# Part of the adjacency product in three float32r products, with six input slots

## The edit

In pairs 1 to 6, the units with numbers 0 to 9 of each block have their first two tiles split. The odd block begins with step 5 and ends with steps 0 to 4, so that its ten such units come right before the ten of the next even block. For a split tile ScalarE copies the turned part of `adj` to float32r (`a_high`), GpSimd subtracts that from the turned part and writes the rest in place as float32r (`a_low`), and L is split once, during pair 0, into `L_high` (ScalarE) and `L_low` (VectorE). TensorE then multiplies high by high, high by rest, and low by high, in place of one float32 product. The slots of `a_in` become six (the places of `x_all` move with them), and seven hooks of the chain move by one or two units.

```diff
--- before.py
+++ after.py
@@ -4,6 +4,7 @@
 from concourse import mybir
 
 F32 = mybir.dt.float32
+F32R = mybir.dt.float32r
 I32 = mybir.dt.int32
 ACT = mybir.ActivationFunctionType
 ALU = mybir.AluOpType
@@ -33,13 +34,23 @@
 PART = ALL_TILES // PARTS
 PART_UNITS = PERIOD // PARTS
 X_PARTS = 8
-IN_SLOTS = 8
+IN_SLOTS = 6
+
+
+
+SPLIT_STEPS = 5
+SPLIT_TILES = 2
+HIGH_SLOTS = 5
+HIGH_AHEAD = 3
+HIGH_L_AT = 23
+EVEN_STEPS = tuple(range(STEPS))
+ODD_STEPS = tuple(range(SPLIT_STEPS, STEPS)) + tuple(range(SPLIT_STEPS))
 X_SLOTS = (IN_SLOTS - 2, IN_SLOTS)
 JUNK_SLOT = IN_SLOTS - 3
 QUADS_OF_SP = (0, 1)
 QUADS_OF_ACT = (2, 3)
 X_OF_BOTH = 2
-FILLED_BY_SP = 4
+FILLED_BY_SP = 2
 FILL_AT = 14
 DMA = 16
 TURNED_EARLY = 4
@@ -48,8 +59,8 @@
 
 
 PAIR_PE = dict(project=1)
-PAIR_ACT = dict(lift=0, v_tanh=4, log=7, tanh=10, store=20)
-PAIR_DVE = dict(sums=7, y=9, squares=10, log_argument=11, m_norm=13, coefs=15, residual=17, variance=18, shift=19)
+PAIR_ACT = dict(lift=0, v_tanh=6, log=9, tanh=12, store=20)
+PAIR_DVE = dict(sums=7, y=10, squares=11, log_argument=12, m_norm=14, coefs=16, residual=18, variance=19, shift=20)
 EVEN_PE, EVEN_ACT, LOAD_X = 17, 16, 21
 LAST_ACT = dict(v_tanh=21, log=23, tanh=25, store=31)
 LAST_DVE = dict(sums=22, y=23, squares=24, log_argument=25, m_norm=27, coefs=28, residual=29, variance=30, shift=31)
@@ -93,12 +104,17 @@
         def next_place():
             return (nc.sbuf_base + 31) // 32 * 32
 
-        a_in = []
+        a_in, a_low = [], []
         for i in range(IN_SLOTS):
             if i == X_SLOTS[0]:
                 x_all = over("x_all", [P, ALL_TILES, D], F32, next_place())
+            a_low.append(over(f"a_low_{i}", [P, GROUPS, STEP_COLS], F32R, next_place()))
             a_in.append(sb(f"a_in_{i}", [P, GROUPS, STEP_COLS]))
+        a_high = sb("a_high", [P, HIGH_SLOTS, SPLIT_TILES, ROWS], F32R)
+        L_at = next_place()
         L = sb("L", [P, ALL_TILES, D])
+        L_low = over("L_low", [P, ALL_TILES, D], F32R, L_at)
+        L_high = sb("L_high", [P, 2 * SPLIT_STEPS * SPLIT_TILES, D], F32R)
         y = sb("y", [P, ALL_TILES, D])
         rows_at = next_place()
         sb("rows_place", [P, PARTS * Numbers.KINDS * PART])
@@ -145,6 +161,8 @@
         L_scaled, L_made = sem("L_scaled"), sem("L_made")
         step_landed = [sem(f"step_landed_{i}") for i in range(IN_SLOTS)]
         unit_turned, unit_multiplied = sem("unit_turned"), sem("unit_multiplied")
+        high_made, low_made, split_multiplied = sem("high_made"), sem("low_made"), sem("split_multiplied")
+        L_high_made, L_low_made = sem("L_high_made"), sem("L_low_made")
         block_copied, block_projected = sem("block_copied"), sem("block_projected")
         sums_taken, y_made, res_made, out_made, stored = (
             sem(n) for n in ("sums_taken", "y_made", "res_made", "out_made", "stored"))
@@ -165,7 +183,15 @@
             if m == 0:
                 step = n // 2
                 return step % 2, 2 * (step // 2) + n % 2
-            return divmod(n, PERIOD)
+            j, i = divmod(n, PERIOD)
+            return j, 2 * (ODD_STEPS if j else EVEN_STEPS)[i // 2] + i % 2
+
+        def is_split(u):
+
+            m, n = divmod(u, PAIR_UNITS)
+            return 0 < m < PAIRS and unit_at(m, n)[1] < 2 * SPLIT_STEPS
+
+        SPLITS = [u for u in range(PAIRS * PAIR_UNITS) if is_split(u)]
 
         def step_at(m, s):
             j, w = unit_at(m, 2 * s)
@@ -175,8 +201,15 @@
 
             return PAIR_UNITS - 2 if b == 0 else PERIOD * (b + 1)
 
-        def place(n):
-            return n // 2 % IN_SLOTS, UNIT_COLS * (n % 2)
+        def place(m, n):
+            return (PAIR_STEPS * m + n // 2) % IN_SLOTS, UNIT_COLS * (n % 2)
+
+        def split_of(w):
+
+            return (slice(UNIT_TILES * w, UNIT_TILES * w + SPLIT_TILES), slice(SPLIT_TILES * w, SPLIT_TILES * (w + 1)))
+
+        def columns_of(at):
+            return slice(at, at + SPLIT_TILES * R)
 
         CHAINS = [(2 * f, 2) for f in range(PAIRS - 1)] + [(BLOCKS - 2, 1), (BLOCKS - 1, 1)]
 
@@ -192,7 +225,7 @@
             return pair_numbers if CHAINS[c][1] == 2 else block_numbers
 
         def load_adj(eng, m, s, quads):
-            slot = s % IN_SLOTS
+            slot = (PAIR_STEPS * m + s) % IN_SLOTS
             j, k = step_at(m, s)
             for q in quads:
                 eng.dma_start(a_in[slot][R * q:R * (q + 1), :, :], adj_v[m, j, k, q]).then_inc(step_landed[slot], DMA)
@@ -249,7 +282,7 @@
             v = nc.vector
 
             def turn(m, n):
-                slot, at = place(n)
+                slot, at = place(m, n)
                 dve.wait_ge(step_landed[slot], QUADS * DMA * ((PAIR_STEPS * m + n // 2) // IN_SLOTS + 1))
                 unit = a_in[slot][:, :, at:at + UNIT_COLS]
                 v.transpose(unit, unit).then_inc(unit_turned, 1)
@@ -339,6 +372,12 @@
                                                   scalar=c_b[:, t % PART:t % PART + 1], in1=L[:, t, :],
                                                   op0=ALU.mult, op1=ALU.add)
                 last.then_inc(L_made, 1)
+
+            def low_L(w):
+                tiles, high = split_of(w)
+                dve.wait_ge(L_high_made, w + 1)
+                v.tensor_tensor(L_low[:, tiles, :], L[:, tiles, :], L_high[:, high, :].bitcast(F32), ALU.subtract)\
+                    .then_inc(L_low_made, 1)
 
             L_step = steps_of(dve, L_s["dve_step"], [0])
 
@@ -501,25 +540,41 @@
                 first.append((TURNED_EARLY + i - 4, lambda i=i: L_rows(i)))
             for i in range(PART_UNITS):
                 first.append((LATE_ROWS + i, lambda i=i: L_rows(PART_UNITS + i)))
+            first += [(PAIR_UNITS - 1, lambda w=w: low_L(w)) for w in range(2 * SPLIT_STEPS)]
             schedule(blocks, first, lambda m: [], chain, PAIR_DVE, LAST_DVE)
 
         @block.scalar
         def _(act):
             a = nc.scalar
 
-            def refills(m, n):
-
-                if n % 2 == 0:
-                    s = n // 2 - 1 + IN_SLOTS
-                    pair, s = m + s // PAIR_STEPS, s % PAIR_STEPS
-                    if pair < PAIRS and (pair, s) >= (0, IN_SLOTS):
-                        act.wait_ge(unit_multiplied, PAIR_UNITS * pair + 2 * (s - IN_SLOTS) + 2)
-                        load_adj(act, pair, s, QUADS_OF_ACT)
+            def refills(u):
+
+                g = u // 2 - 1 + IN_SLOTS
+                if u % 2 == 0 and IN_SLOTS <= g < PAIRS * PAIR_STEPS:
+                    act.wait_ge(unit_multiplied, u)
+                    load_adj(act, *divmod(g, PAIR_STEPS), QUADS_OF_ACT)
+
+            def high(u):
+                h = SPLITS.index(u)
+                slot, at = place(*divmod(u, PAIR_UNITS))
+                act.wait_ge(unit_turned, u + 1)
+                wait(act, split_multiplied, h - HIGH_SLOTS + 1)
+                a.activation(a_high[:, h % HIGH_SLOTS, :, :].rearrange("p i (g r) -> p g i r", r=R),
+                             a_in[slot][:, :, columns_of(at)].rearrange("p g (i r) -> p g i r", r=R), ACT.Copy)\
+                    .then_inc(high_made, 1)
 
             def blocks(m, hooks):
                 for n in range(PAIR_UNITS):
-                    refills(m, n)
+                    u = PAIR_UNITS * m + n
+                    refills(u)
                     run(hooks, n)
+                    if u + HIGH_AHEAD in SPLITS:
+                        high(u + HIGH_AHEAD)
+
+            def high_L(w):
+                tiles, high = split_of(w)
+                act.wait_ge(unit_multiplied, 4 * (w // 2) + w % 2 + 3)
+                a.activation(L_high[:, high, :], L[:, tiles, :], ACT.Copy).then_inc(L_high_made, 1)
 
             def lift_x(g):
                 act.wait_ge(x_turned, g + 1)
@@ -647,6 +702,7 @@
             load_adj(act, 0, X_SLOTS[0] + 1, QUADS_OF_ACT)
             first = list(zip((0, 2, 4), late))
             first += [(6 + w // 2, lambda w=w: scale_L(PART_UNITS + w)) for w in range(PART_UNITS)]
+            first += [(HIGH_L_AT + w // 2, lambda w=w: high_L(w)) for w in range(2 * SPLIT_STEPS)]
             schedule(blocks, first, front, chain, PAIR_ACT, LAST_ACT, lambda: lift_block(BLOCKS - 1))
             act.wait_ge(stored, QUADS * DMA * len(CHAINS))
 
@@ -663,6 +719,14 @@
                     pool.wait_ge(x_in[g // (PERIOD // X_PARTS)], PAIRS // X_PARTS * QUADS * DMA)
                 g_e.tensor_tensor(y[:, tiles, :], x_all[:, tiles, :], x_all[:, tiles, :], ALU.mult)\
                     .then_inc(x_squared, 1)
+            for h, u in enumerate(SPLITS):
+                slot, at = place(*divmod(u, PAIR_UNITS))
+                columns = columns_of(at)
+                turned = a_in[slot][:, :, columns].rearrange("p g (i r) -> p g i r", r=R)
+                rest = a_low[slot][:, :, columns].rearrange("p g (i r) -> p g i r", r=R)
+                rounded = a_high[:, h % HIGH_SLOTS, :, :].rearrange("p i (g r) -> p g i r", r=R)
+                pool.wait_ge(high_made, h + 1)
```

(29 more changed lines are left out.)

## What the kernel has to compute

```python
h = h_add(h_mul(x, embed), embed_bias[None, :])
neigh = exp_map_zero(adj @ log_map_zero(h))
out = h_mul(jnp.concatenate((x, neigh), axis=1), layer)
out = h_add(out, layer_bias[None, :])
return _layernorm(x + out, axis=-1)
```

## Where the time went without the edit

| | before |
|---|---|
| time, median of 3 | 1006.95 us (1006.94 to 1008.06) |
| profiled execution | 1006.71 us, span 1004.9 us |
| PE busy | 950.4 us (95%) |
| PE weight loads | 457.0 us (45%) |
| DVE busy | 829.7 us (83%) |
| ACT busy | 136.1 us (14%) |
| POOL busy | 16.8 us (2%) |
| DMA | 281.89 MB, mean 281 GB/s |

### Profiler output for the unedited kernel

One profiled execution on the slowest core, in us unless ns is written; L12 is line 12 of the kernel. 1 busy time (PEld: TensorE's weight loads), 2 busy tenths in 40 slices (PEclk: granted clock), 3 DMA queues, 4 the chain that ended last, 5 costly groups with the idle time before them and its releaser, 6 DMA issues.

```text
span 1004.9 us, 7956 instructions
## 1 busy us (share of the span) xinstructions
PE 950.4 (95%) x2624; PEld 457.0 (45%) x2624; DVE 829.7 (83%) x1531; ACT 136.1 (14%) x314; POOL 16.8 (2%) x22
## 2 busy tenths in 40 slices
PE   6949999999999999999999999999999999999980
PEld 6813444544444444444444444444444444444440
DVE  4799999499948999399948999399947999399966
ACT  5941300110100010010100010010100010011111
POOL 5000000000000000000000000000000000000000
PEclk9979999999999999999999999999999999999995
DMA  9999999999999999999999999999999999999100
GB/s 206 212 276 337 319 332 313 310 282 321 276 334 308 301 316 301 329 271 314 290 338 316 278 309 300 330 269 321 279 339 323 279 316 298 329 271 323 32 11 11
DMA packets 297273, 281.89 MB, mean 281 GB/s; under 512 B 9872, under 2 KB 297232, under 8 KB 297232
## 3 DMA queue, kind: packets, MB, share of 16 engines
q1 hardware_dynamic: 147008, 142.10, 52.7%
q10 hardware_dynamic: 150224, 139.28, 49.9%
HBM read 277.15 MB, written 4.19 MB: 280 GB/s over the span
## 4 chain that ended last, share of the span: by engine, by line
PE 90%; DVE 8%; ACT 1%; issue 1%; DMA 1%; ACTq 0%; DVEq 0%
PE psum L683 85%; DVE a_in L255 2%; PE psum L728 2%; PE psum L707 1%; PE psum L715 1%; DVE L L338 1%; PE psum L729 1%; PE psum L696 1%; DMA x_all<-x 1%; DVE L_numbers L329 0%; DVE L_numbers L272 0%; DVE L_numbers L270 0%; DVE L_numbers L271 0%; ACT y L603 0%; DVE block_numbers L272 0%
## 5 line engine op out<-in xcount | busy, mean ns | idle before, releaser
L683 PE MATMUL psum<-a_in,L 128*128 128x512 f32 x2048 | 885.3, 594 | 16.4 <-DVE L L338 14.4
L683 PEld LDWEIGHTS psum<-a_in,L 128*128 128x128 f32 x2048 | 388.5, 190 | 500.5 <-issue 475.8
L255 DVE STREAM_TRANSPOSE a_in<-a_in 128x2048 f32<-128x2048 f32 x256 | 573.1, 2285 | 12.5 <-DMA a_in<-adj 10.3
L393 DVE COPY v_numbers<-psum 128x8 f32<-128x8 f32 (+1 forms) x9 | 1.5, 161 | 107.8 <-PE psum L729 107.8
L576 ACT ACTIVATE lifted<-psum 128x512 f32<-128x512 f32 x16 | 9.6, 597 | 440.8 <-issue 431.4
L603 ACT ACTIVATE y<-y,v_numbers 128x128 f32<-128x128 f32 x64 | 25.6, 481 | 116.2 <-PE psum L683 71.9
L728 PE MATMUL psum<-w_v,lifted 128*128 128x129 f32 x128 | 27.7, 306 | 1.2 <-ACT lifted L577 1.2
L728 PEld LDWEIGHTS psum<-w_v,lifted 128*128 128x128 f32 x128 | 20.6, 191 | 9.2 <-issue 6.7
L551 ACT ACT_TABLE_LOAD x12 | 15.4, 1283 | 50.1 <-PE psum L683 38.5
L567 ACT ACTIVATE L<-L,L_numbers 128x128 f32<-128x128 f32 x64 | 18.9, 386 | 11.7 <-DVE L_numbers L376 11.7
L555 ACT ACT_TABLE_LOAD x11 | 14.1, 1283 | 45.5 <-PE psum L683 45.5
(11 more groups left out here) (183 smaller groups left out, 307.7 us busy)
## 6 DMA issues: line engine op xcount, KB each, us to landing
a_in<-adj SPq DMA_DIRECT2D x264, 512.0 KB, 10.0
a_in<-adj ACTq DMA_DIRECT2D x248, 512.0 KB, 12.0
x_rows<-x ACTq DMA_DIRECT2D x32, 128.0 KB, 9.1
x_all<-x SPq DMA_DIRECT2D x28, 128.0 KB, 5.8
out<-y ACTq DMA_DIRECT2D x28, 128.0 KB, 5.5
x_all<-x ACTq DMA_DIRECT2D x4, 128.0 KB, 6.5
out<-y ACTq DMA_DIRECT2D x8, 64.0 KB, 1.8
w_embed<-embed ACTq DMA_DIRECT2D x1, 64.0 KB, 2.7
```

Of the source, the lines that this page charges most:

```text
L255: v.transpose(unit, unit).then_inc(unit_turned, 1)
L683: last = t_e.matmul(bank, L[:, UNIT_TILES * w + i, :], a_in[slot][:, :, at + R * i:at + R * (i + 1)], start=w == 0 and i == 0, stop=w == P ...
```

## A guess before measuring

TensorE was taken to set the pace: 1006.95 - 51.6 = 955.4 us if nothing else binds. Transfers limited to about 320 GB/s would save only 32 us; something between was expected, so 968 us, range 951 to 990.

## On the chip

The edit cost 4.0% of the run time.

The changed kernel takes 1048.52 us (1046.07 to 1062.48, 4 runs) against 1006.95 us, a ratio of 1.0401 with a 95% interval of 1.0386 to 1.0416: it is slower by 4%. The profiled execution took 1049.65 us, with a span of 1047.9 us.

The account below looks back on a forecast made before the run.

Parts of the forecast that it names:

- TensorE's gain: Split tiles on TensorE: three float32r products, 645 ns, replace 860 ns, removing 215 ns on each of 240 tiles, 51.6 us.
- GpSimd as the danger: GpSimd's subtract: about 2.1 us expected; at 4 us or more, split units last 4.0 us, total about 1,074 us; slower 0.11.
- The transfers: Loads of about 34.6 MB a pair must rise from 305 to 330 GB/s; at only about 320, 32 us is saved.
- ScalarE "mostly idle": ScalarE's float32r copies: near 1.1 us each, on an engine taken to be mostly idle.
- VectorE's slack: VectorE idles 107.8 us before the sums, some 12 us a pair, so a 113.4 us pair can shrink by 8.6 us.
- Six slots: Two slots fewer for adj: less in store when transfers are slow, and a few us less in the opening pair.

## Looking back

### Why the prediction was wrong

**TensorE's gain: right, and closer in sum than in its terms.** Forecast was that three float32r products replace a float32 product of 860 ns at some 215 ns each. A split unit (two tiles split, two whole) takes 3.10 us against 3.44 in the run whose transfers were halved, so a split tile costs about (3.10 - 1.72) / 2 = 690 ns, or 230 ns a product: 15 ns more each than estimated, and 170 ns saved a tile instead of 215. The Trainium skill, in "FP8 and Floating Point Precision", section "TensorE Precision Notes", says that true FP32 takes 4 passes through the array; the 860 ns of a tile, 3.7 times the 230 ns of a float32r product, agree with that. With 280 tiles rather than the 240 that were counted, the gain to be had was 7 x 6.7 = 47 us, close to the forecast 51.6; the two errors offset each other, which is luck. The fastest run, with halved transfers, took 973.8 us against 1008.3 of the kernel before run beside it, 34.5 us less.

**GpSimd as the danger: wrong.** The strongest way to slower was to be a subtract of 4 us or more. It takes 2.38 us, less than a split unit, and leaving all of them out gave nothing (1058.5 us against 1048.5). It does hold VectorE up, which the forecast did not have: a 128x8 step that takes 167 ns took up to 2,394 ns while a subtract ran. The Trainium skill, "SBUF — State Buffer", section "SBUF: two separate sides", describes this as a lock that a VectorE instruction with two SBUF inputs and a GpSimd instruction that reads SBUF take in turn; the trace agrees, with 2,394 ns for the step beside 2,378 for the subtract. VectorE was busy for 896.0 us with the subtracts and 835.9 without, yet this was not what set the end.

**The transfers: the step that failed.** The forecast saw that stretches at a share of 1.11 or 1.12 moved between 278 and 330 GB/s, took this for stretches that are slow for a while, without a cause, and allowed them to take at most some 20 of the 52 us, with a mean of 320 GB/s as the worst case. The mean from 190 us to the last refill was 297 GB/s, less than the 305 before. The runs show something else in its place. A step is issued in halves, SyncE's for partitions 0 to 63 and ScalarE's for 64 to 127, and the rate depends on whether both halves are being filled: about 347 GB/s with both and about 205 with one, at the same busy share, within one execution. It is not the number of queues as such: in the kernel before, with both queues in work in partitions 0 to 63, the rate was 207 GB/s. With every transfer issued by SyncE, half after half, it stood at 216 GB/s and the kernel took 1351.4 us. Whenever one half comes late, the two are moved one after the other at the low rate instead of together. From 190 us to the last refill the rate was under 250 GB/s in 146 of 729 us before and in 227 of 762 us after (slices of 1 us); the mean rate that the faster TensorE needs, 324 GB/s, leaves little room for such slices.

**ScalarE "mostly idle": the reading behind that failure.** Its 14% busy time was taken as room for copies of 1.1 us. The copies cost it 142.8 us of work, for which there was room; beside that they wait for VectorE's transposes three units ahead, 177.4 us of waiting, in front of the refills that ScalarE has to issue. A late refill makes VectorE wait for data, this makes the next copy and the next step of the chain wait, and the loop feeds itself. VectorE's slack of some 12 us a pair, which the forecast counted on, was used up by waits for data: 80.0 us in all with the change, and 62.5 us already with six slots and nothing split.

**The main cause of the slowdown** is thus that the transfers of `adj` move for longer with only one half of the partitions in work, while TensorE's faster units ask for more, and that ScalarE's copies bring this about. Two runs show that the transfers bind and that the copies make them late; that it is the stretches with one half in work, and not a mean rate that nothing could exceed, is read from the rates. Halving the bytes, with ScalarE's copies left as they are, takes the kernel without subtracts from 1058.5 to 973.8 us and VectorE's wait for data from 125.6 to 1.4 us. Leaving out the copies instead, with whole transfers and the same products, takes it from 1058.5 to 995.8 us, though TensorE's 42.4 us of waits for the copies go with them. With the subtracts in place, taking away the copies gave 45 us, 1047.4 to 1002.3, and the time under 250 GB/s fell from 227 to 117 us.

**By which way the copies do it is argued, not shown.** The account above is that ScalarE issues its half late. In the traces its second transfer of a step was issued over 5 us after SyncE's in 4 of 112 steps before and in 19 after, but also in 27 without the copies, where the rate was high again. The other way is the longer line from VectorE's transpose over the copy to TensorE, and so to both refills. No run took one away and left the other.

**Six slots: small at the old pace, open at the new.** With six slots and nothing split the kernel took 1015.9 us, 0.9% more, and all of it in the opening and at the end; in between the blocks stood 56.72 us apart as before. Yet VectorE's wait for data rose from 10.3 to 62.5 us in that kernel, which also has the new step order and the moved hooks, without reaching TensorE. Whether eight slots would hide the late halves under the faster units wasn't tried: the new tensors take the room of two.

**What stays open.** Without copies and subtracts VectorE still waited 65.5 us for data and the kernel stayed 22 us above the run with halved transfers. The stretches with one half in work persist there, as they do in the kernel before, and point to ScalarE's waits in the chain, but no run took these away alone. A kernel in which each queue fills both halves of the partitions by turns, so that a late engine does not leave one half idle, wasn't tried either; it would be the plainest test of the account. Why the kernel without subtracts is 11 us slower than the full change is open too.

### What to carry to other kernels

A busy share of the DMA engines is not a rate: look at the GB/s beside it, by queue, and at the partitions that each queue fills. Where two engines issue a half of each step, a wait of one of them leaves its half of the partitions idle; its idle time is not free for work whose inputs come late. Before a faster inner loop is priced, ask what rate its data then needs (here 324 GB/s) and whether every stretch reaches it, not only the mean.

### What the runs showed of the hardware that was not expected

- Transfers from memory into one half of the partitions (0 to 63 or 64 to 127) moved at 192 to 216 GB/s, into both halves at once at 347 to 349, with the 16 engines at a share of about 1.1 either way. Two queues that both filled partitions 0 to 63 moved 207 GB/s. The Trainium skill, "DMA: Bandwidth & Descriptors", section "Issuing engines are not separate DMA queues", says that transfers run on the same 16 DMA engines whoever issues them, and that issuing on several engines only saves the time of issuing. The 207 GB/s of two queues agree; the 1351.4 us with every refill from one engine are no test of it, as the halves then followed each other.
- GpSimd's 128x1024 subtract took 2,378 ns, 2.28 times its 128x512 multiply of 1,042 ns, and 128x8 two-input steps of VectorE beside it, 167 ns alone, took up to 2,394 ns.
- When TensorE had stood for want of a rest, its clock fell. Windows of the changed kernel (us, then busy of PE, PEld, DVE, ACT, POOL, clock, DMA share, GB/s):

```profile
370.00:375.00 5.00, 5.00 (x16) 2.63 (x15) 5.00 (x3) 3.07 (x8) 2.37 (x1) 1.00 1.13 211
375.00:380.00 5.00, 0.95 (x3) 0.12 (x1) 5.00 (x4) 1.06 (x1) 1.85 (x1) 0.82 1.13 214
380.00:385.00 5.00, 4.35 (x8) 2.82 (x9) 4.25 (x2) 1.06 (x1) 0.52 (x2) 0.50 1.14 293
```

After 0.95 us of work in 5 us the granted clock was 0.50, the lower of its two levels (1.2 GHz), and the next products began 0.43 us apart instead of 0.23. Such a wait of TensorE costs more than its own length. Not every wait does: from 385 to 390 us TensorE worked for 3.59 of 5 us, and in the 5 us behind it the clock was 1.00. Over the whole execution the mean granted clock was 0.956 against 0.981 before.
